# Later tables, probability products beside the scores and L2 values in the outputs' bank, in a four-layer cross-attention and FFN kernel

### What does this kernel compute?

```python
x = x + L0_attention(layernorm(x), ctx)   # one head of 512, bias and rmsnorm on q and k
x = x + F0(layernorm(x))                  # base product + LoRA of 28 experts, top 2
x = x + L1_attention(layernorm(x), ctx)   # 32 heads of 128, 8 key/value heads, rope
x = x + F1(layernorm(x))                  # weight stored as 4-bit nibbles, scales, mask; bias
x = x + L2_attention(layernorm(x), ctx)   # 32 heads, 8 key/value heads, rmsnorm on heads
x = x + F2(layernorm(x))                  # LoRA of 4 experts, top 2
x = x + L3_attention(layernorm(x), ctx)   # keys and values of ctx and of x itself, 4 kv heads
x = x + F3(layernorm(x))                  # base product + mixed experts, bias
```

```python
q, k, v = x_n @ wq, ctx @ wk, ctx @ wv           # 512 -> 4096, 1024, 1024
p = softmax(q @ k.T / sqrt(128) + mask)
x = x + (p @ v) @ wo                             # 4096 -> 512
```

### What does the change do?

The constants table is issued one block later. F1's packed table, scales and mask are issued ahead of the block of L1's query group 6 instead of ahead of L1's output group 0; the up tables of F2 and F3 and the cores table go from L1's output group 2 to L2's query group 2; the bias of F1 goes from output group 3 to 5 of L1 and that of F3 to L2's query group 3. Only the first block (L0 q) is loaded in halves. The product of probabilities and values (`output`) is no longer issued ahead of the query product, but inside it, just before the scores. The two value products of L2 write `sum_bank`, with semaphores of their own, and the first output product of L2 waits until ScalarE has copied them. In L1 the turn of x for the layer comes one product later, and at the end the fold of F3's experts comes after `keep_clock` and the last turn of x, with its copy by ScalarE after the copies of the turned x.

```diff
--- before.py
+++ after.py
@@ -95,7 +95,7 @@
 ROWS_IN = 6
 ROW_LOW = 32
 FIRST_ZEROS, MORE_ZEROS = 8, 2
-HALVED = 2
+HALVED = 1
 PLAIN_QUERIES = 4
 SPLIT_OUTPUTS = {"L1": (), "L2": (4, 5, 6), "L3": (4, 5, 6, 7)}
 
@@ -121,7 +121,7 @@
 
 
 
-DENSE = [b_ for b_ in STREAM if b_[1] in ("k", "q", "v")]
+DENSE = [b_ for b_ in STREAM if b_[1] in ("k", "q", "v") and b_[:2] != ("L2", "v")]
 
 GATES = ["F0", "F2", "F3"]
 for f_, before_ in (("F0", ("L1", "v", 0)), ("F2", ("L3", "k", "ctx")), ("F3", ("L3", "q", GROUPS - 1))):
@@ -239,6 +239,7 @@
         first_half = [sem(f"first_half{i}") for i in range(HALVED)]
         f1_ready = sem("f1_ready")
         w_hi, w_lo = sem("w_hi"), sem("w_lo")
+        values_full, values_free = sem("values_full"), sem("values_free")
         dense_full, dense_free = sem("dense_full"), [sem(f"dense_free{i}") for i in range(2)]
         rows_ready, turn_full, turn_free = sem("rows_ready"), sem("turn_full"), sem("turn_free")
         ctx_turned, ctx_plain, ctx_hi, ctx_lo, feat_turned = sem("ctx_turned"), sem("ctx_plain"), sem("ctx_hi"), sem("ctx_lo"), sem("feat_turned")
@@ -283,6 +284,8 @@
                 return wo_done, nth(OUTS, (block_[0], block_[2]))
             if block_[1] == "base":
                 return summed(block_[0])
+            if block_[:2] == ("L2", "v"):
+                return values_full, block_[2] + 1
             return dense_full, nth(DENSE, block_)
 
         HALVES = [slice(0, BLOCK // 2), slice(BLOCK // 2, BLOCK)]
@@ -337,7 +340,7 @@
             sp.dma_start(x[:, :], a["x"]).then_inc(s_x, 16)
             sp.dma_start(c_nat, a["ctx"]).then_inc(s_ctx, 16)
             for n, name in enumerate(STREAM):
-                if name == ("L1", "k", 0):
+                if name == ("L1", "k", 1):
                     sp.dma_start(cst[:, :], a["cst"]).then_inc(s_cst, 16)
                 if name == ("F0", "base"):
                     sp.dma_start(gate_w[:, :], a["gF0"]).then_inc(s_gate, 16)
@@ -346,11 +349,11 @@
                 if name == ("L1", "q", 2):
                     sp.dma_start(m1[:, :], a["m1"]).then_inc(s_mask, 16)
                     sp.dma_start(m2[:, :], a["m2"]).then_inc(s_mask, 16)
-                if name == ("L1", "o", 0):
+                if name == ("L1", "q", 6):
                     sp.dma_start(packed[:, :], a["packed"]).then_inc(s_f1, 16)
                     sp.dma_start(scale16[:, :], a["scale16"]).then_inc(s_f1, 16)
                     sp.dma_start(mask_words[:, :], a["mask8"]).then_inc(s_f1, 16)
-                if name == ("L1", "o", 2):
+                if name == ("L2", "q", 2):
                     sp.dma_start(up["F2"][:, :], a["upF2"]).then_inc(s_up, 16)
                     sp.dma_start(up["F3"][:, :], a["upF3"]).then_inc(s_up, 16)
                     sp.dma_start(cores[:, :], a["cores"]).then_inc(s_up, 16)
@@ -358,9 +361,10 @@
                     f = F2 if name[0] == "L1" else F3
                     sp.wait_ge(dense_full, nth(DENSE, ((F0 if f is F2 else F2).name, "gate")))
                     sp.dma_start(gate_w[:, 0:KC * f.down], a["g" + f.name]).then_inc(s_gate, 16)
-                if name == ("L1", "o", 3):
+                if name == ("L1", "o", 5):
                     sp.wait_ge(dense_full, nth(DENSE, ("L0", "q")))
                     sp.dma_start(bias_rows["F1"][:, :], a["biasF1"].partition_broadcast(P)).then_inc(s_bias[0], 16)
+                if name == ("L2", "q", 3):
                     sp.dma_start(bias_rows["F3"][:, :], a["biasF3"].partition_broadcast(P)).then_inc(s_bias[1], 16)
                 if n == F1_BLOCK:
                     continue
@@ -480,6 +484,10 @@
                 ins.then_inc(turn_free, 1)
 
             def values(lay, j):
+                if lay == "L2":
+                    act.wait_ge(values_full, j + 1)
+                    nc.scalar.activation(v[1][:, j * D:(j + 1) * D], sum_bank[:, :], ACT.Copy).then_inc(values_free, 1)
+                    return
                 use = (lay, "v", j)
                 n = DENSE.index(use)
                 act.wait_ge(dense_full, n + 1)
@@ -683,10 +691,10 @@
             values("L3", "ctx")
             high_x(6)
             attend("L3")
+            norm_x(7)
+            plain_x(7)
             act.wait_ge(fold_full, 1)
             nc.scalar.activation(up["F3"][:, :], score_bank[:, :], ACT.Copy, scale=F3.scale).then_inc(folded, 1)
-            norm_x(7)
-            plain_x(7)
             high_x(7)
             ffn(F3)
 
@@ -1134,6 +1142,14 @@
 
                 stream_raw(bank_free(use), at(*use), lambda c: cT32[:, c, :], True, True, between).then_inc(dense_full, 1)
 
+            def values_l2(j):
+
+                if j == 0:
+                    pe.wait_ge(x_added, nth(SUMS, "F1"))
+                else:
+                    pe.wait_ge(values_free, j)
+                stream_raw(sum_bank[:, :], at("L2", "v", j), lambda c: cT32[:, c, :], True, True).then_inc(values_full, 1)
+
             def dense_x(use, phase, between={}):
 
                 stream_raw(bank_free(use), at(*use), lambda c: x32[:, c * P:(c + 1) * P], True, True, between, plain_of(phase)).then_inc(dense_full, 1)
@@ -1280,7 +1296,7 @@
             pe.wait_ge(x_added, 1)
             base(F0, False)
             turn_middle(F0)
-            dense_ctx(("L1", "v", 1), {0: lambda: experts_up(F0), 1: lambda: turn_rows(("L1", "k", 1)), 2: lambda: turn_x(2)})
+            dense_ctx(("L1", "v", 1), {0: lambda: experts_up(F0), 1: lambda: turn_rows(("L1", "k", 1)), 3: lambda: turn_x(2)})
             pe.wait_ge(ctx_lo, 1)
 
             def attend(lay):
@@ -1337,12 +1353,14 @@
                             ins_ = nc.tensor.transpose(pt_bank[:, j * P:(j + 1) * P], probs[slot][:, j * P:(j + 1) * P], ident)
                         ins_.then_inc(pt_full, 1)
 
-                    if LAG_O < i < GROUPS:
-                        output(i - LAG_O)
                     if i < GROUPS:
-                        inside = {2 if wide else 0: lambda: scores(i - LAG_S)} if i >= LAG_S else {}
-                        if i == LAG_O:
-                            inside[3] = lambda: output(0)
+
+                        def attention_parts():
+                            if i >= LAG_O:
+                                output(i - LAG_O)
+                            scores(i - LAG_S)
+
+                        inside = {2 if wide else 0: attention_parts} if i >= LAG_S else {}
                         if i < PLAIN_QUERIES:
                             dense_x((lay, "q", i), phase, inside)
                         else:
@@ -1358,7 +1376,7 @@
                     if (1 if wide else 0) <= i - LAG_Q < GROUPS:
                         turn_rows((lay, "q", i - LAG_Q))
                     if lay == "L2" and i in VALUE_STEPS:
-                        dense_ctx((lay, "v", VALUE_STEPS.index(i)))
+                        values_l2(VALUE_STEPS.index(i))
                     if 0 <= i - LAG_P < (GROUPS - 1 if lay == "L1" else GROUPS):
                         turn_probs(i - LAG_P)
                     if 0 <= i - LAG_O:
@@ -1366,6 +1384,8 @@
                         n = OUTS.index((lay, g))
                         if g == 0:
                             pe.wait_ge(x_added, SUMS.index(lay))
+                            if lay == "L2":
+                                pe.wait_ge(values_free, len(VALUE_STEPS))
 
                         ahead = {}
                         if lay == "L1" and i == STEPS - 2:
@@ -1403,9 +1423,9 @@
             keep_clock(8)
             turn_x(6)
             attend("L3")
-            fold_experts()
             keep_clock(9)
             turn_x(7)
+            fold_experts()
             gate(F3)
             pe.wait_ge(x_added, nth(SUMS, "L3"))
 
```

### What does the profiler show before the change?

One profiled execution on the slowest core, in us unless ns is written; L12 is line 12 of the kernel. 1 busy time (PEld: TensorE's weight loads), 2 busy tenths in 40 slices (PEclk: granted clock), 3 DMA queues, 4 the chain that ended last, 5 costly groups with the idle time before them and its releaser, 6 DMA issues.

```text
span 317.9 us, 3975 instructions; the slowest of 8 cores (312.2 to 317.9 us)
## 1 busy us (share of the span) xinstructions
PE 302.0 (95%) x1407; PEld 176.5 (56%) x1407; DVE 195.8 (62%) x325; ACT 131.3 (41%) x254; POOL 10.0 (3%) x17
## 2 busy tenths in 40 slices
PE   7889999939999999999999999999999999999995
PEld 5344544525566535544465655757444766677864
DVE  5128226866995583447678776755139988656662
ACT  4421332245422441463565544622346455435531
POOL 1000100000131001000000000000000000000010
PEclk9999999978999999999999999999999999999999
DMA  5999999999999967978666775725998646000000
GB/s 138 296 343 291 341 315 333 345 307 203 315 349 320 308 216 286 296 283 260 225 200 244 263 244 171 270 110 152 279 336 328 236 170 229 0 0 2 1 0 33
DMA packets 12111, 71.83 MB, mean 226 GB/s; under 512 B 1478, under 2 KB 2246, under 8 KB 4156
## 3 DMA queue, kind: packets, MB, share of 16 engines
q1 hardware_dynamic: 12080, 71.57, 68.2%
q10 hardware_dynamic: 12, 0.01, 0.1%
HBM read 71.32 MB, written 0.26 MB: 225 GB/s over the span
## 4 chain that ended last, share of the span: by engine, by line
PE 65%; DMA 12%; SPq 7%; DVE 6%; issue 5%; ACT 4%; DVEq 0%; ACTq 0%
PE bank L1103 26%; DMA w_ring<-in_w 12%; PE bank L1075 7%; PE bank L1069 7%; PE bank L1082 7%; PE o_banks L1327 5%; PE bank L1171 4%; SPq L372 3%; PE bank L1312 2%; ACT w_high L410 2%; PE bank L1302 2%; PE bank L1337 2%; DVE w_low L712 2%; PE o_banks L1237 1%; SPq L351 1%
## 5 line engine op out<-in xcount | busy, mean ns | idle before, releaser
L1103 PE MATMUL bank<-w_ring,oT 128*128 128x512 f32 x144 | 66.7, 599 | 0.1
L712 DVE TENSOR_TENSOR w_low<-w_ring,w_high 128x2048 fp32r<-128x2048 f32 x24 | 54.9, 2290 | 15.1 <-ACT w_high L410 15.1
L1103 PE MATMUL bank<-w_ring,l_rows 128*128 128x512 f32 x128 | 59.1, 600 | 0.9 <-DVEq L793 0.5
L410 ACT ACTIVATE w_high<-w_ring 128x1024 fp32r<-128x1024 f32 x48 | 47.9, 1050 | 5.9 <-DMA w_ring<-in_w 5.9
L1103 PEld LDWEIGHTS bank<-w_ring,oT 128*128 128x128 f32 x144 | 25.5, 190 | 25.5 <-issue 24.3
L1103 PEld LDWEIGHTS bank<-w_ring,l_rows 128*128 128x128 f32 x128 | 22.9, 190 | 25.9 <-issue 23.5
L464 ACT ACTIVATE qT<-bank 128x512 f32<-128x512 f32 x25 | 14.8, 593 | 43.0 <-PE bank L1171 43.0
L506 ACT ACTIVATE s_sb<-s_sb 128x256 f32<-128x256 f32 (+1 forms) x24 | 11.7, 489 | 29.6 <-DVE s_sb L950 29.5
L1103 PE MATMUL bank<-w_ring,cT 128*128 128x512 f32 x48 | 22.7, 594 | 1.0 <-DMA w_ring<-in_w 1.0
L1171 PEld LDWEIGHTS bank<-identity,rows 128*128 128x128 f32 x128 | 15.9, 140 | 11.3 <-issue 9.0
L1327 PE MATMUL o_banks<-pT,v 64*128 64x256 f32 (+1 forms) x96 | 20.1, 424 | 0.6 <-ACT pT L517 0.6
(11 more groups left out here) (160 smaller groups left out, 372.0 us busy)
## 6 DMA issues: line engine op xcount, KB each, us to landing
w_ring<-in_w SPq DMA_DIRECT2D x62, 1024.0 KB, 8.8
w_ring<-in_w SPq DMA_DIRECT2D x4, 512.0 KB, 9.0
packed<-in_packed SPq DMA_DIRECT2D x1, 512.0 KB, 25.1
up_F<-in_upF SPq DMA_DIRECT2D x2, 256.0 KB, 20.1
bias_F<-in_biasF SPq DMA_DIRECT2D x2, 256.0 KB, 24.2
gate_w<-in_gF SPq DMA_DIRECT2D x1, 504.0 KB, 19.0
up_F<-in_upF SPq DMA_DIRECT2D x1, 448.0 KB, 24.1
x<-in_x SPq DMA_DIRECT2D x1, 256.0 KB, 2.8
```

Source lines behind the costliest of these rows:

```text
L410: nc.scalar.activation(high_area(n)[:, half], ring[n % RING][:, half], ACT.Copy).then_inc(w_hi, 1)
L712: nc.vector.tensor_tensor(low_area(n), ring[n % RING][:, :], high_area(n).bitcast(F32), ALU.subtract).then_inc(w_lo, 1)
L1103: ins = nc.tensor.matmul(dst, lhs(c), w[:, c, :], start=first and c == 0, stop=last and c == KC - 1)
```

### How long did it take before?

| | before |
|---|---|
| time, median of 3 | 319.35 us |
| profiled execution | 320.57 us, span 317.9 us (core 3) |
| spans of the 8 cores | 312.2 to 317.9 us, granted clock 0.988 to 1.000 |
| TensorE (PE) busy | 302.0 us, 95% |
| VectorE (DVE) busy | 195.8 us, 62% |
| ScalarE (ACT) busy | 131.3 us, 41% |
| DMA, mean busy share of 0 to 20, 20 to 40, 40 to 60, 60 to 80, 80 to 100 us | 0.83, 0.99, 0.99, 1.00, 0.98 |
| PE busy in the same stretches | 15.96, 19.61, 19.23, 15.10, 20.00 us |

### Faster or slower?

Slower: a run takes 5.3% more time than it did.

| | before | after |
|---|---|---|
| time, median of 4 | 327.89 us (318.26 to 336.6) | 335.74 us (335.34 to 338.17) |
| ratio, 95% interval | | 1.0526 [1.0443, 1.0608] |
| profiled execution, span | 320.57, 317.9 us | 335.34, 333.5 us |
| spans of the 8 cores | 312.2 to 317.9 us | 308.3 to 333.5 us |
| PE busy | 302.0 us | 322.6 us |

In some executions of either kernel, two neighbouring cores (0 and 1, 2 and 3, and so on) are held together at a granted clock of 0.81, for some 160 us in every trace that shows it, and the ratio above sets executions of the changed kernel in which two such pairs were held against executions of the kernel before (319.35 and 318.26 us) that were too short to have had one.

A forecast was written before the change was run, and what follows sets the result against it. TensorE was taken to bound the kernel, except early in L1, where the weight queue is saturated. 2.9 + 2.3 + 0.4 + 0.6 - 0.5 - 0.5 = 5.2 us took 319.35 to about 314.2 us, range 310.8 to 318.2.

The forecast's parts named there:

- The tables leave the queue ahead of the block of L1's query group 5: Early L1: 0.92 MB less queued ahead lands the block 2.9 to 3.0 us earlier; minus 2.9, and 2.3 us of clock.
- A stall of 2 us doesn't lower the clock: L1, scores behind group 5: the stall shrinks to about 2 us, expected too short to lower the clock; saves 2.3 us.
- Output products (probabilities by values) beside the scores: L1's remaining stall: the products fill part of it, up to 0.6 us once; elsewhere the same products in another order.
- L2's values in the outputs' bank: L2: the values leave the dense banks, but TensorE had no wait of note there; nothing.
- The experts' fold behind the last turn of x: Moving the 1.12 us expert fold frees the turn, but its copy then delays the high part of x; nothing.
- The block of L1's query group 6 lands behind the tables: L1: group 6 lands no earlier than before, while TensorE wants it some 5 us sooner; 0.5 us given back.
- Turning x one product later: L1: takes most of a 0.77 us gap, say 0.4 us saved.
- L0's keys in one transfer: L0: loading the keys in one transfer may cost 0.5 us.

The follow-up runs named there:

- the kernel with the pause: The changed kernel, with TensorE also waiting ahead of L1's first stalled scores until group 6's block has landed; unheld cores 311.8 us, 12 of 28 pairs held.

### Why the forecast missed the measured time, and where its mechanism held

**The main cause of the measured 1.0526 is a hold of the clock, not the work that was changed.** The forecast was 314.2 us in a range of 310.8 to 318.2; 335.74 us was measured. A hold is a long stretch in which two neighbouring cores are granted 0.81 of the clock, though nothing in their work differs from the others'. In the profiled execution of the changed kernel, cores 0 and 1 and cores 6 and 7 ran at a granted clock of 0.81, between TensorE's two levels of 1.2 and 2.4 GHz, from 73 to 233 us, and ended at 332 to 333.5 us. Cores 2 and 3 of the same execution, at full clock, ended at 308.3 and 309.4 us. Of the 25.2 us between cores 0 and 2, 23.1 lie where the clock is at 0.81: 8.0 us in L1, 0.9 in F1, 13.8 in L2 and 0.4 in F2; L3, behind the hold, has none of it, and the rest is 1.6 us in F3, where the clock fell once more, and 0.5 us at the start. Since the time is that of the slowest core, one held pair is enough. The kernel before has the same hold: its held cores take 333 to 335 us as a rule (up to 360 in two executions), its others 311 to 318, and two of its four executions beside the first measurement took 336.4 and 336.6 us.

**The step that failed: the clock outside of one stall was taken to stay full.** The forecast priced the clock only where the profile of before showed it low (0.68 and 0.63 for 10 us, behind a wait of TensorE of 4.90 us in L1, called the stall below) and had no term, and no room in its range, for a clock that another execution is granted. The times of before had a 336.6 among them, 17 us over the others, in plain sight; no term of the sum could make 17 us, and it should have been read as an outcome that the changed kernel can have as well. The Trainium skill ("TensorE: Matmul & The Clock Gate", Part 1) describes a limiter that takes a whole die to 13/16 of its clock once three of its cores do dense products. The traces agree on the level, 0.81. They differ on the reach: over all executions on record, all four cores of a die were held 30 times, and 50 times only one of its pairs, with the other pair at 0.96 to 1.00; in 32 of 35 executions of the kernel before in one set of rounds no core was held at all.

**Whether the change makes the hold more frequent is likely, not settled.** Held pairs in the same rounds, changed kernel against the kernel before: 4 of 24 against 5 of 140; 20 of 32 against 9 of 44; 7 of 28 against 10 of 68. It is more each time, but the share moves as much from one set of rounds to the next as from kernel to kernel (the last ran on another chip), pairs of one execution are not independent, and by executions the last set is 4 of 7 against 9 of 17. The first comparison, 5 executions of 5 against 2 of 4 (the latter by their times), was such a draw. The obvious reason, that the shorter stall near 63 us brings the hold, was tested and falls: with a wait of 2.1 to 4.0 us put back (on the traced cores that were not held yet), 12 of 28 pairs were held. With the output products moved alone it was 17 of 32, with the tables moved alone 12 of 56 and 1 of 48. What in the changed kernel would bring the hold stays open.

**Without the hold the kernel is faster, by somewhat less than was forecast, and the sum came near by luck.** In two sets of rounds the ratio was 0.9845 [0.9814, 0.9877] and 0.9896 [0.9875, 0.9917], 4.9 and 3.3 us of 318 where 5.2 were forecast; in the first the time was 314.21 us, the forecast 314.2. The median span of the cores that were not held falls by 3.8 to 4.1 us (314.1 to 310.05, 313.15 to 309.2, 313.2 to 309.35). The total is near, but its terms are not, and they erred in both directions:

- *The tables leave the queue ahead of the block of L1's query group 5, for which the stall waits: 2.9 us, and 2.3 us of clock.* Too large. With the tables moved alone the ratio was 0.9968 and 0.9957, and cores that were not held gained 0.7 to 1.3 us in the median. The 4.90 us stall was that of the slowest core; the other seven cores of that execution stalled for 1.9 to 4.1 us, and those of another execution for 1.9 to 3.4 us. 1.9 us is a floor that the transfer does not remove: VectorE makes the low parts of two blocks in a row (4.49 us) ahead of its work on the scores. That about 2 us would remain was forecast rightly. So was the price of the low clock where it lasts: at the same wait of 1.90 us, a core that had it took 2.55 us more in L1 (80.25 us) than those that had not (77.7 us).
- *A stall of 2 us doesn't lower the clock.* Not so. In two profiled executions with the tables moved alone, all 16 cores waited 1.90 or 1.91 us, and the clock fell behind it on 7 of them, to 0.50 from 65 to 70 us on one. The changed kernel showed it behind none of its waits of 1.27 to 1.29 us, on 32 cores of four executions.
- *Output products (probabilities by values) beside the scores, where they fill part of the stall: up to 0.6 us, once.* Far too small, and for another reason; it is the largest part. Alone it gave 3.0 us in the median of cores that were not held: 1.3 us in L2, 0.8 in L3 and the rest in L1 (77.0 us against 77.7 and more). The filling itself is worth nothing: the output products do take 0.63 us out of the stall and leave 1.27, but a new wait of 0.59 us for rows that VectorE makes follows, and the step takes 7.69 us with and without them. The forecast had the order elsewhere at nothing, as the same products in another order. In the trace a step of L2 takes 8.31 us instead of 8.53, with TensorE busy throughout in both. Before, start to start, the output block takes 3.53, the probability products 0.63 and the first query pass 1.05 us; moved, the output block takes 3.04, the first query pass 1.33 and the probability products 0.63. That is 0.2 us for the order alone, in three steps of L1 and in three of L2; the rest of L2's gain is a wait of 0.58 us for the turned probabilities that goes, and most of L3's is a wait of 0.54 us at the scores. What TensorE does in the 0.2 us was not separated.
- *L2's values in the outputs' bank: nothing.* 0.85 us, by elimination, since no run has it alone: L2 took 80.07 us with the products moved alone and 79.2 us with the whole change, the tables put back or not. A 0.49 us wait of TensorE in an early product of L2, in the trace of before, is gone; the other 0.36 us were not traced.
- *The experts' fold behind the last turn of x: nothing.* It costs. F3 took 9.1 us on every core of the kernel before and 9.3 us with the fold moved, and 10.9 us on the cores whose clock fell in it: 3 of 8, 2 of 8 and 7 of 8 in three profiled executions with the moved fold and no held pair, and on none of 40 cores in five executions with the fold where it was. The fold was not moved alone, so that it brings the fall is argued from where the fall lies. The nine products of `keep_clock` now end 3.2 us ahead of the base product's first pass instead of 1.7 us. As the slowest core decides, it takes back up to 1.8 us.
- *The block of L1's query group 6 lands behind the tables: 0.5 us back.* On most cores nothing: ScalarE waits for it (1.30 us on one) and TensorE doesn't. Where ScalarE waited 2.1 to 2.6 us, on three of eight cores in one repetition, L1 took 0.3 to 0.7 us longer, so there the term was right. The small waits behind it (0.6 and 0.3 us) are there with the products moved alone as well, so they aren't the tables'.
- *Turning x one product later: 0.4 us. L0's keys in one transfer: 0.5 us back.* The first was right: the gap of 0.77 us is 0.35 us in the changed kernel. The second was too large: L0 ended at 27.4 us in the median of the profiled cores that load the keys in halves, and at 27.5 us in those that load them whole.

F3 in the repeated changed kernel, core 4, its timeline and two of its stretches:

```profile
302.38 0.60 ACT L697 ACTIVATE up_F<-bank 128x512 f32<-128x512 f32 x1 [0.61 <-PE bank L1236]
302.87 0.62 ACT L457 ACTIVATE xT_hi<-l_rows 128x512 fp32r<-128x512 f32 x1
...
303.64 1.82 PE L1090 MATMUL bank<-w_high,xT_hi 128*128 128x512 f32 x4 [0.30 <-ACT xT_hi L457]
```

```profile
304.00:306.00 2.00, 2.00 (x6) 1.61 (x5) 0.89 (x3) 0.29 (x2) 0.00 (x0) 0.50 0.00 0
306.00:308.00 2.00, 2.00 (x8) 1.39 (x7) 0.00 (x0) 0.28 (x1) 0.00 (x0) 0.67 0.00 0
```

The fold's copy (L697) stands ahead of the high part of x (L457), for which TensorE waits; its first pass then takes 1.82 us, and 1.17 us on a core whose clock stays up. The same order keeps the turned x from starting the base product sooner (5.2 us after the addition into x, 5.0 before), as was forecast; the fall of the clock was not.

### What carries over to other kernels?

Look at the granted clock of every core before a ratio is explained: where some cores of one execution end 25 us behind others that do the same work, the spread is the result, and the cores at full clock measure the change. When one of a kernel's few times lies 17 us above the others, a forecast needs a second outcome with its own chance. And the order of products on a busy TensorE is worth a look by start-to-start times: here 0.2 us in each of six steps, unseen in the idle columns, made about as much (1.3 us) as the transfers that the profile's longest wait pointed to (0.7 to 1.3 us).

### What did the runs show of the hardware?

- In the four traces that show it, on 16 cores, the hold at 0.81 lasts 159.6 to 160.8 us wherever it begins: from 73 to 233 us on four cores of the changed kernel, from 48 to 208 us on two cores of the kernel with the products moved alone, and from about 15 to 175 us on two cores of the kernel with the pause. The second in its trace, core 6 (start and end):

```profile
48.00:50.00 2.00, 2.00 (x5) 0.86 (x4) 1.53 (x3) 0.00 (x0) 0.00 (x0) 0.84 0.96 313
50.00:206.00 156.00, 155.49 (x663) 86.34 (x661) 98.13 (x158) 64.04 (x123) 6.37 (x5) 0.81 0.79 247
208.00:210.00 2.00, 2.00 (x10) 0.99 (x7) 1.87 (x4) 0.03 (x1) 0.00 (x0) 1.00 0.32 127
```

- That is not its only length. In seven executions of 136, of either kernel and of the one with the tables moved alone, some held cores had mean clocks of 0.816 to 0.882 and spans of 339.6 to 359.9 us. None of these was traced; a mean of 0.817 over a span of 358 us means that nearly the whole of it was held. One pair was held for less (0.961, 317 to 318 us).
- It takes cores in pairs of neighbours (0 and 1, 2 and 3, 4 and 5, 6 and 7), one to three pairs in an execution and never one core alone; the four held cores of the first profile entered it within 1 us of each other, and the two pairs of the kernel with the products moved alone 25 us apart (48 and 73 us).
- A core held for 160 us loses 20 to 25 us of some 310, and TensorE's busy digits do not show it. Under the hold the changed kernel keeps about 1 us of its gain: the median of its held cores is 333.0 us, that of the kernel before 333.85, executions with longer holds left out.
